# The first three groups of an attention pair loop, written out on three engines

**Profile.** How to read it: one execution, slowest core, us unless ns; L and a number is a source line. 1 busy time by engine, 2 the same in 40 slices (tenths; PEclk the granted TensorE clock), 3 DMA queues, 4 the chain that set the end, 5 groups by cost and what they waited for, 6 DMA issues and landing times.

```text
span 608.7 us, 14366 instructions
## 1 busy us (share of the span) xinstructions
PE 574.3 (94%) x4273; PEld 472.7 (78%) x4273; DVE 533.6 (88%) x1733; ACT 457.0 (75%) x1376; POOL 438.2 (72%) x510
## 2 busy tenths in 40 slices
PE   4898999999999999999998699999999999999978
PEld 3787899988998888998865467777777777777766
DVE  4977899989998999999879889999999999999873
ACT  2787999888897988988773766866866866866932
POOL 6667567766677666776617388798798788789871
PEclk9998999999999999999997989999999999999999
DMA  8930000000000000000002100100100101000000
GB/s 271 365 145 0 3 2 2 3 3 1 2 2 3 2 2 2 2 1 4 1 2 69 36 13 23 36 20 15 34 25 10 34 30 64 0 9 10 0 10 17
DMA packets 14462, 19.35 MB, mean 32 GB/s; under 512 B 1458, under 2 KB 12226, under 8 KB 13636
## 3 DMA queue, kind: packets, MB, share of 16 engines
q1 hardware_dynamic: 14404, 18.64, 9.1%
HBM read 12.87 MB, written 1.57 MB: 24 GB/s over the span
## 4 chain that ended last, share of the span: by engine, by line
PE 79%; DVE 8%; ACT 4%; POOL 3%; issue 3%; DMA 1%; SPq 0%; DVEq 0%; ACTq 0%; POOLq 0%
PE psum L1258 13%; PE psum L1460 7%; PE psum L1330 6%; PE psum L1486 6%; PE psum L1279 6%; PE psum L1480 6%; PE psum L1302 5%; PE psum L1268 5%; PE psum L1349 5%; PE psum L1289 5%; PE psum L1343 4%; PE psum L1314 3%; PE psum L1467 3%; PE psum L1214 2%; PE psum L1474 2%
## 5 line engine op out<-in xcount | busy, mean ns | idle before, releaser
L473 POOL TENSOR_TENSOR pxy<-epx 128x1024 f32<-128x1024 f32 x48 | 90.5, 1905 | 0.2 <-ACT epx L993 0.2
L374 POOL TENSOR_TENSOR pbias<-dist,slope 96x292 f32<-96x292 f32 x64 | 69.5, 1087 | 21.9 <-POOL kT L364 9.6
L487 POOL TENSOR_TENSOR wh<-wh 128x1024 f32<-128x1024 f32 x34 | 80.3, 2363 | 6.4 <-DVE wh L855 5.5
L359 POOL TENSOR_TENSOR rn<-rn,half 128x12 f32<-128x12 f32 x32 | 73.4, 2293 | 2.7
L855 DVE SCALAR_TENSOR_TENSOR wh<-psum,gsil 128x1024 f32<-128x1024 f32 x48 | 58.2, 1216 | 12.1 <-PE psum L1467 5.1
L1258 PE MATMUL psum<-Wq_sb,xnT_all 128*128 128x128 f32 x384 | 62.1, 285 | 1.4 <-ACT xnT_all L1071 1.1
L953 ACT ACTIVATE up_sb<-up_sb,rowmin 96x98 f32<-96x98 f32 (+1 forms) x128 | 51.7, 406 | 13.1 <-DVE rowmin L634 13.1
L1258 PE MATMUL psum<-Wkv_sb,aT_all 128*128 128x128 f32 x384 | 59.0, 277 | 0.0
L953 ACT ACTIVATE S<-S,rowmin 96x98 f32<-96x98 f32 (+1 forms) x128 | 51.7, 407 | 8.3 <-DVE rowmin L634 8.2
L1258 PEld LDWEIGHTS psum<-Wq_sb,xnT_all 128*128 128x128 f32 x384 | 51.1, 194 | 5.2 <-issue 1.7
L840 DVE TENSOR_TENSOR pxy<-psum,pxy 128x2048 f32<-128x2048 f32 x24 | 53.7, 2279 | 0.0
(11 more groups left out here) (164 smaller groups left out, 1565.9 us busy)
## 6 DMA issues: line engine op xcount, KB each, us to landing
oTs<-oT SPq DMA_DIRECT2D x8, 512.0 KB, 3.5
Wkv_sb<-Wkv SPq DMA_DIRECT2D x2, 1024.0 KB, 11.7
oT<-patches SPq DMA_DIRECT2D x4, 384.0 KB, 6.0
out<-hid SPq DMA_DIRECT2D x12, 128.0 KB, 1.7
Wq_sb<-Wq SPq DMA_DIRECT2D x1, 1024.0 KB, 8.7
Wout_sb<-Wout SPq DMA_DIRECT2D x1, 1024.0 KB, 13.5
Wup_sb<-WupT SPq DMA_DIRECT2D x1, 1024.0 KB, 15.0
down_sb<-downT SPq DMA_DIRECT2D x1, 1024.0 KB, 16.2
```

Source lines behind the costliest of these rows:

```text
L359: nc.gpsimd.tensor_tensor(rn[:], rn[:], half[:, 0:4 * TPG], ALU.pow).then_inc(a_rn, 1)
L374: nc.gpsimd.tensor_tensor(pbias[:, hh, :], dist[:], slope[:, bass.ds(m * 2 + hh, 1)].broadcast_to([QB, SC]), ALU.mult).then_inc(a_bias, 1)
L473: nc.gpsimd.tensor_tensor(pxy[:, h], e[:, h * EX:(h + 1) * EX].unsqueeze(2).broadcast_to([P, EX, NKEY]), e[:, RH * EX + h * NKEY:RH * EX + ...
L487: nc.gpsimd.tensor_tensor(wh[:, into, :], wh[:, into, :], wh[:, other, :], ALU.add).then_inc(f_sum, 1)
```

**Timings so far.**

| | us |
|---|---|
| time, median of 3 runs | 610.59 (609.38 to 611.42) |
| profiled execution, own time | 610.77 |
| profiled execution, span | 608.7 |
| TensorE matmuls (PE), busy | 574.3 (94%) |
| VectorE (DVE), busy | 533.6 (88%) |
| ScalarE (ACT), busy | 457.0 (75%) |
| GpSimd (POOL), busy | 438.2 (72%) |
| attention, first to last copy of a pair's output | 68.5 to 329.2 |

**Reference program.**

```python
h = tokens(x, ...)                       # layernorm, 768 -> 256, layernorm
h = concatenate([h, txt], axis=1)        # (8, 192, 256)
# attention over layernorm(h)
q = l2norm(xn @ Wq) * q_scale; k = l2norm(concat(null_k, x @ Wk)) * k_scale
sim = einsum('bhid,bhjd->bhij', q, k) * 8 + slopes * bias     # causal mask
h = h + (softmax(sim) @ v) @ Wout
# feed-forward over layernorm(h)
h = h + silu(x @ W_up.T) @ W_down.T + top_k_experts(x)
```

**Patch.** On VectorE, ScalarE and GpSimd the engine loop over the first three groups becomes a Python loop. The three bodies then stand one behind the other in the program of each engine, and their wait values and slices are constants. `wait_alone`, which waits and then bumps a semaphore, is kept. TensorE's and the DMA queue's programs are unchanged.

```diff
@@ GpSimd
-            with pool.Fori(0, GROUPS - 1) as g:
+            for g in range(GROUPS - 1):
                 group(g * PAIRS, g, False)
             group((GROUPS - 1) * PAIRS, GROUPS - 1, True)
@@ VectorE
-            with dve.Fori(0, GROUPS - 1) as g:
+            for g in range(GROUPS - 1):
                 group(g, False)
             group(GROUPS - 1, True)
@@ ScalarE
-            with ac.Fori(0, GROUPS - 1) as g:
+            for g in range(GROUPS - 1):
                 group(g, False)
             group(GROUPS - 1, True)
```

**Outcome.** Faster: a run takes 1.1% less time than it did.

The changed kernel took 603.89 us (603.65 to 604.84) against 610.95 us for the kernel before beside it: a ratio of 0.9892, 95% interval 0.987 to 0.9913.

A forecast was written before the change was run, and what follows sets the result against it. TensorE was taken as the bound in the pair loop. Of about 2.0 us lost in the looped stretch, 1.8 us was taken as gain: 610.6 - 1.8 = 608.8 us, range 607.4 to 610.9 us.

The forecast's parts named there:

- VectorE's two turns: In the pair loop, VectorE idles 2.9 us in all where its engine loop turns; 1.3 us reaches TensorE's transposes, up to 2.0.
- The sum: Looped stretch: 23 undisturbed pairs of 8.30 us need 190.9 us, 192.9 us pass, so about 2.0 us are lost.
- Neither holds TensorE elsewhere in the loop: Pair loop: ScalarE and GpSimd lose their turns too, but neither delays TensorE elsewhere in the loop; no size given.
- The last group and the feed-forward stage stay as they are and simply start earlier: Behind the loop: the last group and feed-forward stage stay unchanged and only start earlier; no gain of their own given.
- The pauses that were feared: Added bodies: longer straight code arrives late and VectorE pauses; two pauses more than now make 612.6 us; chance of slower 0.10.

**Why the prediction was wrong.**

**The main cause of the measured gain, in two parts.** Writing out the loop saved 2.7 us inside it. It saved 2.2 us more behind it: VectorE and GpSimd met differently at the end of attention, so that TensorE waited 0.3 us there in place of 2.0 us, and its clock fell less. With the loop written out but the old meeting put back by one wait, the kernel took 606.57 us, the changed kernel beside it 604.38 us and the kernel before 609.83 us. So the meeting with what follows it is worth 2.2 us (by the means 2.3, standard error 0.6) and the rest 3.3 us, of which the trace shows 2.7 us in the loop. The first comparison gave 7.1 us and this one 5.45 us. Of the 6.9 us between the first two traces 0.6 us lie in the loading stage, which the change does not touch, and 3.6 us behind the loop; how long the clock is at half differs from execution to execution of one program.

**Where the loop loses: right in part.** The prediction put the loss at VectorE's two turns and let it reach TensorE at the transposes. The two pairs at a turn take 9.9 and 7.6 us, 0.8 us more than two ordinary pairs, which makes 1.5 us for both turns. With VectorE alone written out they took 8.33 us each, but the one pair of 8.2 us in each group went up to 8.33 us as well, and 1.1 us came. The rest of the 2.7 us is in the ordinary pairs.

**How much the loop loses: too small.** The sum took 8.30 us for an undisturbed pair, from the kernel before, and 1.8 us lost against it. The changed kernel's pairs take 8.27 us, so that over 26 pairs 2.66 us came.

**"Neither holds TensorE elsewhere in the loop", of ScalarE and GpSimd: wrong.** With VectorE alone written out pairs stayed at 8.33 us; with ScalarE and GpSimd written out they came to 8.27 us. The traces point to GpSimd. In nearly every pair of the loop a VectorE division of 0.3 us starts beside GpSimd's bias product and ends with it: after 0.72 us in the three kernels that keep GpSimd's loop, and after 0.65 us in the five that have it written out, where the product comes 0.06 us earlier. Alone, VectorE's part gave 1.1 us over the stretch and that of the other two 0.2 us, and together they gave 2.7 us. ScalarE and GpSimd were not written out one by one.

**"The last group and the feed-forward stage stay as they are and simply start earlier": this step failed.** The four pairs behind the loop's stretch did (32.34 us in both), but the last took 9.11 us in place of 10.99. In the kernel before two of VectorE's last four divisions start beside GpSimd's products and take 1.9 us each instead of 0.3; in the changed one GpSimd's negation ahead of them comes 0.29 us later against VectorE, and only one does. TensorE's wait at the last transposes fell from 2.0 to 0.3 us. In the kernel before, its clock went to half behind that wait, and 32 matmuls took 6.1 us; after, they took 3.8 us in one trace and 5.4 us in another.

**Was it the meeting?** Put back into the changed kernel by a wait of VectorE's last two divisions, it brought TensorE's wait (2.2 us) and 2.2 us of the time back; eight of its ten executions had the mean clock of the kernel before, 0.983, and none of the changed kernel's had. Taken out of the kernel before by holding GpSimd's product back, it gave 2.3 us (608.33 against 610.6 us), though the products then met two other operations. The loop's share stood in both: 2.7 us between the two kernels with that wait.

**The clock.** Over all executions the kernel before had a mean granted clock of 0.983 in 42 of 49, the changed kernel 0.986 or 0.989 in all 13. Two executions of the kernel before that had 0.989 took 605.87 and 606.26 us; the seven of the changed kernel at 0.989 have a median of 603.65 us. At 0.986 the medians are 608.1 us (four executions) and 605.0 us (six). At the same clock the difference is thus 2.4 and 3.1 us, about the loop's 2.7 us. The meeting is not all that sets the clock. With VectorE alone written out it is as in the kernel before, and yet 8 of 10 executions had 0.986. In all three traces with TensorE's wait of 2.0 to 2.2 us the clock was at half in the 32 matmuls behind it; with the wait of 0.3 us it was so in one trace of three. What decides there stays open.

**The pauses that were feared:** the prediction's strongest way to the other side was that the longer code of the three engines does not arrive in time. In the added bodies VectorE has no idle like that at a turn. In the last 20 us the kernel before lost another 1.5 us to a half clock after a gap that the changed kernel has as well without the fall; what decides it stays open. Open too is why GpSimd's negation comes later. From the record of its wait to its start it took 0.156 us in the three kernels with GpSimd's and ScalarE's loops kept and 0.445 us in the five with them written out.

**What to carry to other kernels.**

The turn of an engine loop can cost far more on one engine than on another: here 2.8 us on VectorE and 0.3 us on GpSimd and ScalarE. The costs of several engines' loops can hide each other: with VectorE's loop alone left in, 0.2 us of the 2.7 us within the loop came here, so try them written out together. Before saying that what follows a change only starts earlier, look behind it for places where two engines meet by tenths of a microsecond, such as VectorE's `tensor_scalar` beside a long GpSimd product, and for a wait of TensorE there: here a meeting that fell otherwise was worth 2.2 us. Compare traces by the starts of an instruction that both run equally often, which tells at once in which stretch a gain arises, and take a second trace of each program before a half clock in one of them is put down to the change.

**What the runs showed of the hardware.**

- A taken branch of VectorE at the end of the loop's body cost 2.8 us to the next instruction (122.6 to 125.5 us), with an instruction fetch in between; GpSimd's and ScalarE's cost 0.3 us, with 169 and 279 recorded instructions in the body against VectorE's 317.
- A VectorE division of 0.3 us that starts beside GpSimd's 1.9 us product takes 1.9 us, whereas `match_replace` beside the same products keeps its 0.2 us. In the run with GpSimd held back, two VectorE operations with both inputs in SBUF took 0.98 and 2.39 us beside them, in place of 0.41 and 0.68 us.
- With a register instruction ahead of it, GpSimd's bias product came 0.06 us later in an ordinary pair, and the VectorE division that ended with it took 0.72 us in place of 0.65 us.
- Behind a TensorE wait of 2.0 to 2.2 us its clock went to 1.2 GHz for 6.8 us in the kernel before and in the one with the meeting put back, and for 3.4 us with VectorE alone written out. Behind a wait of 0.3 us it went there for 3.4 us in one trace of the changed kernel, and held at 2.4 GHz in the other and with only ScalarE and GpSimd written out. With GpSimd held back the wait was 1.4 us, and the clock was at half for 3.4 us with the loop kept and held with the loop written out.
